# In the tiles gathered from x, the edge matmuls come first in TensorE's second slot, and the gate product and the topwT copy move ahead of the norm

### What does this kernel compute?

```python
def gnn(x, edge_src, edge_dst, edge_weight, eps, w1, b1, w2, b2):
    msgs = edge_weight[:, None] * x[edge_src]
    agg = jax.ops.segment_sum(msgs, edge_dst, num_segments=N)
    h = (1.0 + eps[0]) * x + agg
    h = jax.nn.relu(h @ w1 + b1)
    return h @ w2 + b2

def ffn(x, ...):                       # shared MLP plus 4 experts, top 2 of them
    all_out = experts_mlp(x, ...)      # 256 -> 128 -> 64 -> 256, relu, for each expert
    shared = shared_mlp(x, ...)        # 256 -> 256 -> 128 -> 256, relu
    gates = softmax(x @ gW + gb)
    topv, topi = top_k(gates, 2)
    topw = softmax(topv)
    return shared + sum(all_out[topi] * topw)

x = x + gnn(layernorm(x), src, dst, edge_weight, ...)
x = x + ffn(layernorm(x))
```

### What was edited?

In the tiles gathered from x (t < 6), TensorE's second slot (g = 1) runs this slot's edge matmuls first, then `p_third` of three tiles back, then `p_xn2T` of two tiles back; before, it ran `p_xn2T`, `p_third`, edge matmuls. In the same tiles VectorE's first slot runs the gate product `d_h2T` ahead of `d_xn2`; before, it ran it after `raw_select`. In all tiles ScalarE's first slot runs the copy `a_topwT` ahead of `early`, which has work only in the tiles gathered from x. The later tiles are as they were.

```diff
@@ ScalarE's slot
                 if g == 0:
                     node(a_gex2, act, t, 3)
                     node(a_inv2, act, t, 2)
+                    node(a_topwT, act, t, 3)
                     early(act, t, g)
-                    node(a_topwT, act, t, 3)
@@ TensorE's slot
-                if g == 1:
+                raw = isinstance(t.n, int) and t.n < RAW
+                if g == 1 and raw:
+                    edge(edge_aggregate, pe, t, g, 0)
+                    wait(pe, x2_ready, t.n - 1)
+                    node(p_third, pe, t, 3)
+                    wait(pe, a1_ready, t.n - 1)
+                    node(p_xn2T, pe, t, 2)
+                elif g == 1:
                     wait(pe, a1_ready, t.n - 1)
                     node(p_xn2T, pe, t, 2)
                     wait(pe, x2_ready, t.n - 1)
@@
-                edge(edge_aggregate, pe, t, g, 0)
+                if not (g == 1 and raw):
+                    edge(edge_aggregate, pe, t, g, 0)
@@ VectorE's slot, g == 0
                     early(dve, J, raw_stats)
+                    raw = isinstance(t.n, int) and t.n < RAW
+                    if raw:
+                        node(d_h2T, dve, t, 3)
                     node(d_xn2, dve, t, 2)
                     early(dve, J, raw_select)
-                    node(d_h2T, dve, t, 3)
+                    if not raw:
+                        node(d_h2T, dve, t, 3)
```

### What does the profiler show before the change?

The page is one execution under the profiler, slowest core; times in us unless marked ns, Lnnn a source line. Parts: engine busy times, 40 slices in busy tenths (PEclk is TensorE's granted clock), DMA queues, the critical chain, the costliest instruction groups (busy, mean ns, idle before and its releaser), DMA issues.

```text
span 2157.9 us, 47834 instructions
## 1 busy us (share of the span) xinstructions
PE 1877.0 (87%) x13411; PEld 1741.8 (81%) x13411; DVE 1293.5 (60%) x5943; ACT 531.8 (25%) x1812; POOL 1580.6 (73%) x1671
## 2 busy tenths in 40 slices
PE   2778899988988998989889888899898899889988
PEld 2767788888878887878878888888888888888887
DVE  7885666655565656555555555565555565555554
ACT  4443322222221222212121222122222122121223
POOL 7656777777777777777777777777777777777772
PEclk9988999998998999898998998898898899998999
DMA  9943344444444444444444444444444444444441
GB/s 376 334 152 115 110 126 127 126 119 126 121 124 119 126 123 123 126 119 127 119 126 119 126 119 126 119 127 125 121 125 120 119 126 126 119 127 119 126 119 53
DMA packets 129012, 287.42 MB, mean 133 GB/s; under 512 B 32048, under 2 KB 72112, under 8 KB 128976
## 3 DMA queue, kind: packets, MB, share of 16 engines
q0 software_dynamic: 79728, 217.82, 34.9%
q1 hardware_dynamic: 45936, 48.09, 6.8%
q10 hardware_dynamic: 3312, 21.10, 2.6%
HBM read 261.20 MB, written 25.69 MB: 133 GB/s over the span
## 4 chain that ended last, share of the span: by engine, by line
POOL 47%; PE 24%; issue 20%; DVE 4%; DMA 2%; ACT 1%; POOLq 1%; DVEq 0%; ACTq 0%; SPq 0%
POOL rows L282 47%; PE p_agg L605 11%; PE p_C L736 3%; PE p_A L882 2%; DVE bst L360 2%; PE p_B L730 2%; DMA rows<-xn,idx 2%; PE p_A L879 1%; PE p_A L877 1%; PE p_F L653 1%; PE p_D L855 1%; PE p_A L670 1%; DMA agg<-in_x 1%; PE p_F L713 1%; PE p_B L727 1%
## 5 line engine op out<-in xcount | busy, mean ns | idle before, releaser
L282 POOL DMA_INDIRECT rows<-xn,idx x1525 | 1448.7, 950 | 474.0 <-issue 450.7
L605 PEld LDWEIGHTS p_agg<-sel,rows 128*128 128x128 f32 x6644 | 870.2, 212 | 251.5 <-issue 171.3
L605 PE MATMUL p_agg<-sel,rows 128*128 128x64 f32 x6644 | 888.1, 296 | 193.5 <-DMA rows<-xn,idx 102.5
L588 DVE TENSOR_SCALAR sel<-iota_f,relc,wc 128x64 f32<-128x64 f32 x1502 | 365.8, 341 | 43.4 <-DVE grank L813 26.2
L756 ACT ACTIVATE s1T<-p_B,wpk 128x128 f32<-128x128 f32 x196 | 61.4, 364 | 659.8 <-PE p_B L730 659.7
L736 PE MATMUL p_C<-xn2T,wpk 128*128 128x128 f32 x1568 | 206.8, 289 | 0.0
L736 PEld LDWEIGHTS p_C<-xn2T,wpk 128*128 128x128 f32 x1568 | 199.8, 207 | 0.0
L763 ACT ACTIVATE e1T<-p_C,wpk 128x128 f32<-128x128 f32 x392 | 112.0, 368 | 128.0 <-PE p_C L736 128.0
L282 POOL DMA_INDIRECT rows<-in_x,src_i x102 | 97.4, 954 | 47.5 <-issue 29.0
L882 PE MATMUL p_A<-wpk,h2T 128*128 128x256 f32 x392 | 124.7, 450 | 0.0
L730 PE MATMUL p_B<-xn2T,wpk 128*128 128x128 f32 x784 | 123.4, 305 | 0.0
(11 more groups left out here) (112 smaller groups left out, 2200.3 us busy)
## 6 DMA issues: line engine op xcount, KB each, us to landing
rows<-xn,idx POOLq DMA_INDIRECT x1525
xn<-agg ACTq DMA_DIRECT2D x14, 896.0 KB, 5.2
xnt<-xn SPq DMA_DIRECT2D x98, 128.0 KB
xt<-in_x SPq DMA_DIRECT2D x98, 128.0 KB
out<-y SPq DMA_DIRECT2D x98, 128.0 KB
agg<-in_x ACTq DMA_DIRECT2D x9, 896.0 KB, 7.8
agg<-in_x SPq DMA_DIRECT2D x5, 896.0 KB, 12.5
wpk<-in_packed SPq DMA_DIRECT2D x7, 243.0 KB, 16.1
```

The costliest lines, as they stand in the source:

```text
L282: nc.gpsimd.indirect_dma_start(rows[:, st.par, k, :], None, table, bass.IndirectOffsetOnAxis(at, 0)).then_inc(rows_landed[b], 16)
L588: last = nc.vector.tensor_scalar(sel[:, g, n, :], iota_f[:], edge_node_of(st, g, k), edge_weight_of(st, g, k), ALU.is_equal, ALU.mult)
L605: last = nc.tensor.matmul(bank_[:, c * WIN:(c + 1) * WIN], rows[:, st.par, K0[g] + k, c * P:(c + 1) * P], sel[:, g, k, :], start=(k == 0), ...
```

### How long did it take before?

| | |
|---|---|
| time, median of 3 (lowest, highest) | 2157.02 us (2155.66, 2160.01) |
| profiled execution: its own time, its span | 2159.76 us, 2157.9 us |
| busy: TensorE, VectorE, ScalarE, GpSimd | 87%, 60%, 25%, 73% |
| chain that ended last: GpSimd, TensorE, issue, VectorE | 47%, 24%, 20%, 4% |
| gathers from xn, from x | x1525 at 950 ns, x102 at 954 ns |

### What was expected?

The prediction took the chain between VectorE and TensorE in tiles 2 to 5 to bound the kernel there, the gathers only from 306.60 us. Its terms, 1.2 + 3 x 2.5 + 2 = 10.7 us over 2157, gave 2168 us, range 2161 to 2177.

### Faster or slower?

The edit cost 0.64% of the run time.

The kernel took 2171.99 us (median of 5, 2170.05 to 2176.21), against 2157.02 us before: ratio 1.0064, 95% interval 1.0051 to 1.0078, so 13.8 us more (0.0064 x 2157). The profiled execution took 2171.99 us with a span of 2170.2 us, 12.3 us more than the span before.

What follows compares the result with a forecast made beforehand.

Steps and rivals of the forecast that it cites:

- the new order doesn't shrink TensorE's idle time: Ahead of TensorE's second slot: `sel` would end at about 152.3 us in tile 4, where `p_xn2T` had started at 150.22.
- the same 7.03 us: TensorE's work behind the wait in tile 4, 150.22 to 157.25 us before, was to take as long in the new order.
- ScalarE's copy of the transposes: Ahead of `p_first`: 0.36 us that the edge matmuls used to hide; in tile 2, with the transposes, about 1.2 us.
- ScalarE's chunk of 3.55 us in tile 3: Held back by the late copy, it runs ahead of the activation that VectorE waits for: an estimated 2 us more.
- a delay of TensorE in tiles 2 to 5 moves the end by as much: About 90 to 190 us into the span the chain alternates between VectorE and TensorE, so delays there reach the end in full.
- the forecast 2.5 us of each tile: Tiles 3, 4 and 5: `p_first` starts later by this much, in tile 4 at about 159.8 instead of 157.25 us.
- the way to the other side: Edge matmuls free buffers earlier, gathers get ahead and make up the delay before 306 us: 2157 us; no separate chance given.
- the sum of 10.7 us: The whole forecast loss: 1.2 us in tile 2, 3 x 2.5 in tiles 3 to 5, 2 for ScalarE's chunk.

### Why was the prediction right, and which of its steps missed?

The forecast was 2168 us, 2161 to 2177, slower with 0.88; 2171.99 us was measured, slower by 0.64%. The direction and the range held. Two of the steps that led there did not.

**That the new order doesn't shrink TensorE's idle time but makes it longer, by about 2.1 us in each tile: right.** `sel` is written after the norm, so the edge matmuls, put first, found nothing to do: they waited 7.67, 5.47 and 5.92 us in tiles 3 to 5, released by the last `sel`, where `p_xn2T` had waited 5.76, 3.80 and 3.79 us, so 1.9, 1.7 and 2.1 us less. TensorE's order is what costs: with the two moves of VectorE and ScalarE alone the kernel was where it was (1.0004 of before, 0.9995 to 1.0014); with TensorE's new order alone it took 1.0047 of before (1.0030 to 1.0064).

**That TensorE does the same work in another order in the same 7.03 us: wrong, and this is the main cause of the loss.** With the edge matmuls first the stretch from the end of the wait to `p_first` took 9.66, 9.80 and 9.21 us in the three tiles, with the idle time for ScalarE's copy of the transposes in it. After the wait TensorE's granted clock is 0.50, which is 1.2 GHz. In the old order that level fell on `p_xn2T` and `p_third` (4.19 us in tile 4) and the edge matmuls had 0.92 of full speed. In the new order it stayed at 0.50 through 5.39 us of edge matmuls and was 0.55 over `p_third`, `p_xn2T` and the copy behind them. The other traces have the same in tiles 3 to 5, and tile 6 is told below: where the edge matmuls came first behind an unfilled idle time (nine tiles, in three kernels) they took 5.38 or 5.39 us, and where `p_xn2T` and `p_third` came first (twelve tiles, in four kernels, one of them with part of its idle time filled) they took 2.79 to 3.53 us. The Trainium skill, on the page "TensorE: Matmul & The Clock Gate", section "What's actually happening", puts it that "activity releases the throttle". The traces agree in so far as in these stretches the clock rose behind work.

Two runs show that this is the cause. When 16 matmuls that nobody reads filled the idle time of the changed kernel in tiles 3 to 5, with the late `sel`, the copy and the order of all other work as they were, it took 1.0024 of before instead of 1.0064: 8.6 of 13.8 us were gone, and the edge matmuls took 2.8 to 3.7 us instead of 5.4. A shorter filling, of 8 matmuls, gave the kernel before nothing (1.0007, 0.9995 to 1.0018). And when the wait for `sel` was left at the head of the slot, but `p_xn2T` and `p_third` came first behind it, the kernel took 1.0009 of before (1.0000 to 1.0019), with the idle time as long as in the change. There the stretch behind the wait took 7.23, 6.17 and 7.27 us. The sums are 28.7 us and 20.7 us, so the order behind the wait costs 8.0 us in the three tiles; 3 x 0.46 = 1.4 us of that is TensorE's idle time for the copy, and some 6.6 us are left to the clock.

**That ScalarE's copy of the transposes comes into the open: right.** Some 0.4 us were put for it in each of tiles 3 to 5, where TensorE's idle time for it was 0.46 us, and 1.2 us together with the transposes in tile 2, where 0.88 us was measured.

**That ScalarE's chunk of 3.55 us in tile 3, held back by the late copy, costs 2 us: right.** `d_h` started 1.76 us after the transposes that it needs had ended, because ScalarE's `s1T` ran behind the chunk.

**That a delay of TensorE in tiles 2 to 5 moves the end by as much: wrong for part of it.** Counted from each kernel's own `p_first` of tile 2, `p_first` was 15.3 us late in tile 5 and 10.8 us in tile 8; 4.5 us had been given back before the chain went over to the gathers. In the run with the old order and only the wait for `sel` ahead of it, `p_first` was 5.4 us late in tile 5 and 0.4 us in tile 8, so there the longer wait, on which 2.1 of the forecast 2.5 us of each tile rested, cost nearly nothing at the end; 2.8 us of it came back in tile 6. In the changed kernel too more than half of what is given back comes in tile 6, where the kernel before runs its edge matmuls at the lower clock and neither of these two does. From the timeline of TensorE, before:

```profile
200.63 5.22 PE L605 MATMUL p_agg<-sel,rows 128*128 128x64 f32 x24
```

and after:

```profile
217.89 2.79 PE L605 MATMUL p_agg<-sel,rows 128*128 128x64 f32 x24
```

That gives back 2.4 us. Why tile 6 has the lower clock in one kernel and not in the other, with the same order there, no run tells; it stays open, and with it how much of the wait would have been left at the end without this.

**That the edge matmuls could free their buffers earlier and let the gathers make up the delay, the way to the other side: it didn't come.** Counted from each kernel's own `p_first` of tile 2, the edge matmuls of the second slot ended 0.1 us earlier in tile 3 than before, and 6.4 us later in tile 4.

So the sum of 10.7 us came near the 13.8 us by two errors that nearly cancel: the clock behind the wait was left out (6.6 us), and the delay was carried to the end in full, though 4.5 us of it were given back. That the number came this near was luck. The delay that was left at tile 8, 12.8 us with the 2.0 us of tile 2, stayed to the end: the span grew by 12.3 us.

### What carries over to other kernels?

Before work is moved into an engine's idle time, look in the trace for when its inputs are written, not only for when the engine is free: here the last `sel` ended 1.7 us after the idle time did. After an idle time of TensorE, what came first here paid for the lower clock, and it lasted longer in one order than in the other; read the granted clock by stretches rather than carrying a stretch's time over from the old order. A delay in a stage that doesn't set the pace for good has to be followed to the handover: here later tiles gave 4.5 of 15.3 us back.

### What did the runs show of the hardware that was not expected?

Two stretches, both in tile 4, busy throughout by the trace and behind an idle time of over 5 us, brought the clock back at different times. With only the wait for `sel` ahead of the old order, 3.55 us of 128- and 256-column matmuls ran at 0.55 and the 24 matmuls of 64 columns behind them at 1.00. In the changed kernel 5.39 us of the 64-column matmuls ran at 0.50 and the wider work behind them at 0.55. The wide work first is not enough by itself: in tile 6 of the kernel before, 4.07 us of the same `p_xn2T` and `p_third`, behind an idle time of 2.44 us, ran at 0.50, and the 5.02 us of edge matmuls behind them at 0.50 too.

Adding 16 matmuls that nobody reads, 5.8 us, to the idle time of the changed kernel made the work behind them faster: in tile 4 it took 5.25 us at a clock of 1.00, for the stretch that took 9.80 us without them.
